# Attention of a two-layer decoder as eight pipelined jobs

## The chip, the cores and the metric

The kernel runs on one core of a Trainium2 chip. The metric is the device time of one execution in microseconds (us). The kernel before takes 456.91 us, the median of three runs (456.37 to 457.36).

## The reference

A decoder of two layers works on x of 8 batches x 128 tokens x 128 features, with a context of 77 rows per batch. Layer 0 is self attention, cross attention and a mixture of eight experts; layer 1 a windowed sparse attention, a plain cross attention and a quantised feed-forward part. Each sublayer is followed by a residual sum and a layer norm. The change touches the first two sublayers only:

```python
q = (x @ Wq.T).reshape(B, S, H, Hd)          # H = 16 heads of Hd = 8
k = (x @ Wk.T).reshape(B, S, H, Hd)
v = (x @ Wv.T).reshape(B, S, H, Hd)
energy = jnp.einsum('bqhd,bkhd->bhqk', q, k)
attn = jax.nn.softmax(energy / jnp.sqrt(jnp.float32(D)), axis=-1)
out = jnp.einsum('bhqk,bkhd->bqhd', attn, v).reshape(B, S, D)
x1 = layernorm(x + out)
# cross attention: q from x1, k and v from the context (77 keys), biases, an output projection
x2 = layernorm(x1 + cross_attention(x1, ctx) @ Wo + bo)
```

## The kernel before

All instructions are written by hand, one stream per engine, and each stream is executed in order; semaphores join them. The order of the work is the order of the code.

Batches go in pairs (p = 0, 1); PAIRS is 4. A *share* (class `Share`, L354) is one pair of batches of one kind, self or cross, and passes these steps:

- TensorE projects keys and queries (`project`, L660) into PSUM banks; ScalarE copies their high parts to bf16 (`keep_high`, L1115), VectorE subtracts them to leave the low parts (`split_self`, L1368); for cross attention VectorE first adds the biases (`add_bias`, L1377) and GpSimd makes the low parts (L498). Values likewise (L684, L1133, L1384). A head's 8 features, high and low parts and a row for the maximum fill 32 partitions, so four heads share 128.
- `max_scores` (L695) computes the scores into banks 0 to 3, VectorE takes the row maxima (`row_maxes`, L1390), TensorE turns them (`turn_maxes`, L713) and VectorE subtracts them from the queries (`lower_queries`, L1398).
- `exp_scores` (L723) computes the scores again, transposed, into the same banks 0 to 3; ScalarE takes the exponentials (`exps_of`, L1139). The upper halves of the f32 numbers serve as high parts; the low parts come from GpSimd for rows j = 0, 1 (`low_probs`, L485) and from VectorE for j = 2, 3 (`split_probs`, L1404).
- `weigh` (L739) multiplies them by the values, 64 matmuls for each batch; VectorE divides by the sums (L1419, L1426). For cross attention the result is turned and projected (L754, L759). Then come the residual sum (L1445, L1451), statistics, a power on GpSimd (L482) and the apply (L1365), which leaves x1 or x2.

The bank of a share is 4 + p for self and 6 + p for cross (`OWN`, L319); self keys are projected into banks 6 and 7 (`SELF_KEYS`, L320). `rounds` (L382) sets the order: a round with the self share of pair 0 alone, a hardware loop of three rounds, each with the self share of pair t + 1 and the cross share of pair t, and a round with the last cross share alone. In a round all projections and maxima of both shares come first, then exponentials and weighing of both. Inputs are loaded in the loop as their buffers come free (`load_inputs`, L412); x2 is copied by GpSimd to its place (L511) and stored from there (L427).

After the attention come the router, the experts and layer 1, which the change doesn't touch but for a semaphore's name, for storage that is shared with the attention, and for x2 being read once it is written in place.

## Time and profile before

| what | value |
|---|---|
| median of three runs | 456.91 us |
| the profiled execution: its own time | 457.7 us |
| its span | 455.9 us |
| TensorE busy | 291.5 us (64%) |
| VectorE busy | 320.1 us (70%) |
| ScalarE busy | 168.7 us (37%) |
| GpSimd busy | 185.9 us (41%) |
| attention, first projection to last apply | 10.5 to 178.95 us |

The profiled execution's own time is 1.8 us longer than its span, which covers what the trace records from its first instruction to its last. Busy times are shares of that span. In the names of the rows PE is TensorE, PEld its weight loads, DVE VectorE, ACT ScalarE, POOL GpSimd and SP SyncE, a queue of DMAs. An arrow names output and input. Idle time in brackets stands with what ended it.

### The profile page before, as it was taken

How to read it: one execution, taken by the hardware profiler on the slowest of the kernel's cores; microseconds unless marked ns; L12 is line 12 of the kernel's file. 1: busy time of each engine (PE TensorE's matmuls, PEld its weight loads, DVE VectorE, ACT ScalarE, POOL GpSimd, SP SyncE). 2: the span in 40 equal slices, each digit the busy share in tenths (PEclk: the TensorE clock that was granted, in tenths of full speed). 3: DMA queues.
4: the chain of work that ended last, by engine and by line, in shares of the span. 5: the costliest groups of instructions: out<-in, count | busy, mean ns of one | idle time of the engine just before them, and what ended most of it. 6: DMA issues, size and time to landing. Idle time of an engine off the chain costs nothing.

```text
span 455.9 us, 10401 instructions
## 1 busy us (share of the span) xinstructions
PE 291.5 (64%) x3613; PEld 235.3 (52%) x3613; DVE 320.1 (70%) x1383; ACT 168.7 (37%) x316; POOL 185.9 (41%) x256
## 2 busy tenths in 40 slices
PE   0579599779868658269950576377866786575322
PEld 0458378559646546149850254356754575464001
DVE  0678777886886573875006546999999999636685
ACT  0334352253443331023320257356655564122341
POOL 5041372364344541077750414556655555101001
PEclk9958656755955755569995658666777665565555
DMA  7700000100010000024612000000000000000001
GB/s 282 241 14 12 20 4 13 30 12 12 0 30 0 23 1 24 1 57 143 185 61 93 0 1 3 1 2 2 1 0 0 0 0 1 0 1 0 1 0 46
DMA packets 13616, 15.01 MB, mean 33 GB/s; under 512 B 3663, under 2 KB 10425, under 8 KB 13459
## 3 DMA queue, kind: packets, MB, share of 16 engines
q1 hardware_dynamic: 12563, 12.75, 8.9%
q0 software_dynamic: 1024, 1.89, 1.4%
q8 instruction: 16, 0.26, 0.2%
q14 instruction: 13, 0.11, 0.1%
HBM read 11.18 MB, written 3.67 MB: 33 GB/s over the span
## 4 chain that ended last, share of the span: by engine, by line
DVE 39%; PE 30%; issue 13%; POOL 8%; ACT 4%; DMA 3%; SPq 1%; DVEq 1%; POOLq 0%; ACTq 0%
DVE hT L1757 11%; DVE best L1755 9%; PE bank L680 6%; POOL parts_all L490 5%; PE bank L893 4%; DVE self_max L1394 3%; PE bank L906 3%; PE bank L842 2%; PE bank L938 2%; DMA wa<-pack_a 1%; PE bank L763 1%; PE bank L762 1%; DVE h_max L1865 1%; DVE x_all L1684 1%; PE bank L748 1%
## 5 line engine op out<-in xcount | busy, mean ns | idle before, releaser
L1757 DVE MATCH_REPLACE8 hT<-best,hT 128x96 f32<-128x96 f32 x192 | 44.0, 241 | 0.0
L490 POOL TENSOR_TENSOR parts_all<-probs_odd 128x512 bf16<-128x512 f32 (+1 forms) x16 | 20.0, 1269 | 44.6 <-ACT probs_odd L1146 44.6
L1001 PE MATMUL bank<-wa,kept 128*96 128x128 f32 x64 | 13.5, 380 | 34.3 <-DVE kept L1767 34.3
L1755 DVE MAX8 best<-hT 128x8 f32<-128x96 f32 x192 | 32.9, 243 | 0.0
L680 PE MATMUL bank<-xT_in,wa 128*128 128x128 f32 x128 | 24.1, 374 | 10.5 <-DMA wa<-pack_a 10.5
L1146 ACT ACTIVATE probs_odd<-bank 128x512 f32<-128x512 f32 (+1 forms) x32 | 16.4, 596 | 34.2 <-PE bank L734 34.2
L1001 PEld LDWEIGHTS bank<-wa,kept 128*96 128x96 f32 x64 | 10.1, 173 | 36.5 <-DVE kept L1767 36.2
L538 POOL TENSOR_TENSOR rstd<-var,neg_half 128x4 f32<-128x4 f32 x8 | 8.2, 1031 | 50.5 <-DVE var L1678 50.5
L680 PEld LDWEIGHTS bank<-xT_in,wa 128*128 128x128 f32 x128 | 23.4, 287 | 10.5 <-issue 10.5
L1010 PEld LDWEIGHTS bank<-vw,hid 96*32 96x32 f32 x512 | 23.4, 155 | 8.6 <-ACT hid L1266 8.6
L1010 PE MATMUL bank<-vw,hid 96*32 96x17 f32 x512 | 24.3, 216 | 5.6 <-ACT hid L1266 5.6
L524 POOL DMA_INDIRECT uT<-xb_dram,pair x16 | 17.8, 1110 | 18.2 <-issue 17.6
L1409 DVE TENSOR_TENSOR parts_all<-probs_all 128x512 bf16<-128x512 f32 (+1 forms) x16 | 21.2, 1366 | 5.5 <-ACT probs_all L1146 5.5
L490 POOL TENSOR_TENSOR parts_all<-probs_all 128x512 bf16<-128x512 f32 (+1 forms) x16 | 22.2, 1408 | 6.2 <-ACT probs_all L1146 6.2
L1266 ACT ACTIVATE hid<-bank 96x512 f32<-96x512 f32 x16 | 9.3, 592 | 33.9 <-PE bank L1001 33.9
L587 POOL TENSOR_TENSOR parts_all<-best,probs_all 128x768 f32<-128x768 f32 x8 | 11.9, 1486 | 23.1 <-DVE best L1755 23.1
L1394 DVE TENSOR_REDUCE self_max<-bank 128x4 bf16<-128x512 f32 x32 | 19.9, 688 | 0.6 <-PE bank L708 0.6
L498 POOL TENSOR_TENSOR cross_qT<-q_full,cross_q_high 128x512 bf16<-128x512 f32 x8 | 9.1, 1157 | 25.8 <-ACT cross_q_high L1127 25.7
L1409 DVE TENSOR_TENSOR parts_all<-probs_odd 128x512 bf16<-128x512 f32 (+1 forms) x16 | 14.7, 960 | 6.6 <-ACT probs_odd L1146 6.6
L530 POOL DMA_INDIRECT y_dram<-k_all,pair x16 | 15.8, 987 | 7.2 <-issue 4.6
L893 PE MATMUL bank<-xbT,w_in 128*128 128x256 f32 x64 | 17.5, 421 | 1.9 <-ACT xbT L1198 0.9
L1666 DVE COPY k_all<-bank 128x256 f32<-128x256 f32 x8 | 3.4, 424 | 21.2 <-PE bank L906 21.2
(324 smaller groups left out, 1032.6 us busy)
## 6 DMA issues: line engine op xcount, KB each, us to landing
w_in<-w SPq DMA_DIRECT2D x16, 256.0 KB, 2.8
wb<-pack_b SPq DMA_DIRECT2D x1, 1405.5 KB, 9.2
y_dram<-x3T_all SPq DMA_DIRECT2D x2, 512.0 KB, 6.5
xb_dram<-x_all SPq DMA_DIRECT2D x16, 64.0 KB, 1.6
got_all<-y_dram SPq DMA_DIRECT2D x2, 512.0 KB, 4.3
wa<-pack_a SPq DMA_DIRECT2D x1, 776.0 KB, 6.2
wa<-pack_a SPq DMA_DIRECT2D x1, 641.5 KB, 4.5
xT_in<-x_cols SPq DMA_DIRECT2D x8, 64.0 KB, 1.9
```

What stands on the lines that cost most here:

```text
L490: g.tensor_tensor(p_low[at][j][0:K], probs[at][j][0:K], p_high[at][j][0:K], ALU.subtract).then_inc(S("probs01_ready"), 1)
L524: g.indirect_dma_start(out=xb_all[:, e, h, :], out_offset=None, in_=xb_dram, in_offset=bass.IndirectOffsetOnAxis(ap=pair[:, e, h:h + 1], a ...
L530: g.indirect_dma_start(out=y_dram, out_offset=bass.IndirectOffsetOnAxis(ap=pair[:, e, h:h + 1], axis=0), in_=yb_all[:, e, h, :], in_offset ...
L680: last = mm(bank[dst_bank][:, gi * width:(gi + 1) * width], w[:, gi * P:(gi + 1) * P], src[:], start=True, stop=True)
L893: last = mm(bank[2 + 2 * p + c // 2][:, (c % 2) * CAP:(c % 2 + 1) * CAP], w1_in[p][:, c * P:(c + 1) * P], xbT[p][:], start=True, stop=True)
L1001: last = pe.transpose(bank[3 + h][0:SEEN, i * P:(i + 1) * P], kept[p][:, 4 * h + i, :], ident)
L1010: last = mm(bank[5][32 * q:32 * q + 32, h * (HE + 1):(h + 1) * (HE + 1)], keptT[:, q // 2 * 4 + gi * 2 + q % 2, 32 * j:32 * j + 32], vw[p] ...
L1146: sc.activation((probs_all, probs_odd)[at][0:K, j * G * T:(j + 1) * G * T], bank[j][0:K, :], ACT.Exp, scale=SCALE[share.a]).then_inc(S("ex ...
L1394: v.tensor_reduce(maxes[a][p][:, :, 32 * j + MAXROW], bank[j][:, 0:G * K].rearrange("q (g k) -> q g k", g=G), AX.X, ALU.max).then_inc(S("m ...
L1409: v.tensor_tensor(p_low[at][j][0:K], probs[at][j][0:K], p_high[at][j][0:K], ALU.subtract).then_inc(S("probs23_ready"), 1)
L1755: step = v.max(best[p][:, r, i, :], src[:, i, :])
L1757: step = v.match_replace(work[p][:, i, :], best[p][:, r, i, :], src[:, i, :], TAKEN)
```

## The change

Attention becomes eight jobs, in the order self 0, self 1, cross 0, self 2, cross 1, self 3, cross 2, cross 3 (`ORDER`). The streams are unrolled: ten stages, and in stage i the job i (y) is projected and its maxima taken, while the job i - 1 (x) has its exponentials taken and is weighed, and the job i - 2 (z) gets its layer norm. Within a stage the instructions of x and y alternate. Each job projects keys, queries and values into one bank per batch, 4 + p or 6 + p by turns, so that the queries are projected when the keys have been split. Banks 0 and 1 serve the scores for maxima, banks 2 and 3 those for exponentials, each for two rows j at a time. All inputs are loaded at the start into storage that is used later, and x2 is written in place without GpSimd's copy.

TensorE's stage is the last function of this extract.

```diff
-        OWN = {"self": (4, 5), "cross": (6, 7)}
-        SELF_KEYS = (6, 7)
+        OWN = ((4, 5), (6, 7))
...
+            for b in (0, 1):
+                sp.dma_start(xT_all[:, b * T:(b + 1) * T], x_cols[b]).then_inc(S("xT_loaded"), 16)
             sp.dma_start(wa[:, 0:COLS_A["wq2"][0]], pack_a[:, 0:COLS_A["wq2"][0]]).then_inc(S("wa_loaded"), 16)
+            sp.dma_start(xT_all[:, 2 * T:TOK].rearrange("d (b t) -> d b t", b=B - 2), x_cols[2:B].rearrange("b d t -> d b t")
+                         ).then_inc(S("xT_more_loaded"), 16)
+            sp.dma_start(x_all[:], x_rows.rearrange("b t d -> t b d")).then_inc(S("x_loaded"), 16)
             sp.dma_start(wa[:, COLS_A["wq2"][0]:WIDTH_A], pack_a[:, COLS_A["wq2"][0]:WIDTH_A]).then_inc(S("wa2_loaded"), 16)
...
+                if (a, what) == ("self", "q"):
+                    pe.wait_ge(S("self_k_ready"), job.n(p))
...
+            def max_scores(job, p, j0):
+                if j0 == 0:
+                    pe.wait_ge(S(f"{job.a}_q_ready"), job.n(p))
+                    pe.wait_ge(S(f"{job.a}_k_ready"), job.n(p))
+                if job.i + p + j0 > 0:
+                    pe.wait_ge(S("max_ready"), job.before(p) * 4 + j0)
+                for gi in range(G):
+                    for j in (j0, j0 + 1):
+                        rows = slice(32 * j, 32 * j + 32)
+                        last = mm(bank[j % 2][:, gi * job.K:(gi + 1) * job.K], job.qT(p)[rows, gi, :],
+                                  job.kT(p)[rows, gi, :], start=True, stop=True)
...
+            def stage(z, x, y):
+                if x:
+                    exp_scores(x, 0, 0)
+                if y:
+                    if z:
+                        pe.wait_ge(S(f"{z.a}_sum_done"), z.n(1))
+                    for p in (0, 1):
+                        if y.a == "cross":
+                            turn_x1(y, p)
+                    for p in (0, 1):
+                        project(y, "k" if y.a == "self" else "q", p)
+                if x:
+                    exp_scores(x, 0, 2)
+                if y:
+                    project(y, "q" if y.a == "self" else "k", 0)
+                    project(y, "q" if y.a == "self" else "k", 1)
+                if x:
+                    weigh(x, 0, 0)
+                    exp_scores(x, 1, 0)
+                if y:
+                    project_values(y, 0)
+                    project_values(y, 1)
+                    max_scores(y, 0, 0)
+                if x:
+                    weigh(x, 0, 2)
+                    exp_scores(x, 1, 2)
+                if y:
+                    max_scores(y, 0, 2)
+                if x:
+                    weigh(x, 1, 0)
+                if y:
+                    max_scores(y, 1, 0)
+                if x:
+                    weigh(x, 1, 2)
+                if y:
+                    max_scores(y, 1, 2)
+                if x and x.a == "cross":
+                    turn_attention(x, 0)
+                    turn_attention(x, 1)
+                if y:
+                    turn_maxes(y, 0)
+                if x and x.a == "cross":
+                    output_projection(x, 0)
+                    output_projection(x, 1)
+                if y:
+                    turn_maxes(y, 1)
```

VectorE's stream for one self job of two batches, from its query splits to its divides, is this in the kernel before (its first round):

```order
L1373 TENSOR_TENSOR self_qT<-bank,self_q_high 128x512 x2
L1394 TENSOR_REDUCE self_max<-bank 128x4 x8
L1387 TENSOR_TENSOR self_v_low<-bank,self_v_high 128x16x8 x2
L1402 TENSOR_TENSOR self_qT<-self_qT,bank 128x512 x2
L1409 TENSOR_TENSOR parts_all<-probs_odd 128x512 x2
L1409 TENSOR_TENSOR parts_all<-probs_all 128x512 x2
L1419 RECIPROCAL self_rec<-bank 128x16 x2
L1426 TENSOR_TENSOR attn<-bank,self_rec 128x128 x2
```

In the changed kernel the same stretch of the stage in which self pair 2 (128 keys) is projected beside the exponentials of cross pair 0 (77 keys) reads:

```order
L1317 TENSOR_TENSOR qT<-bank,q_high 128x512 x2
L1330 TENSOR_TENSOR v_low<-bank,v_high 128x16x8 x2
L1336 TENSOR_REDUCE max<-bank 128x4 x2
L1350 TENSOR_TENSOR parts_all<-probs_odd 77x512 x2
L1336 TENSOR_REDUCE max<-bank 128x4 x2
L1358 RECIPROCAL cross_rec<-bank 128x16
L1336 TENSOR_REDUCE max<-bank 128x4 x2
L1358 RECIPROCAL cross_rec<-bank 128x16
L1362 TENSOR_TENSOR got_all<-bank,cross_rec 128x128 x2
L1336 TENSOR_REDUCE max<-bank 128x4 x2
L1344 TENSOR_TENSOR qT<-qT,bank 128x512
```

Query splits, low values and maxima of one job now alternate with the low probabilities (parts_all), reciprocals and divides of another, and the eight maxima have come apart into four twos.

ScalarE's stream for a self job before, in the first round (high parts of keys, queries and values, then exponentials):

```order
L1130 ACTIVATE self_k_high<-bank,wa 128x512 x2
L1127 ACTIVATE self_q_high<-bank,wa 128x512 x2
L1136 ACTIVATE self_v_high<-bank 128x16x8 x2
L1146 ACTIVATE probs_odd<-bank 128x512 x4
L1146 ACTIVATE probs_all<-bank 128x512 x4
```

And in the changed kernel in the same stage as above (self pair 2 beside cross pair 0):

```order
L1094 ACTIVATE probs_all<-bank 77x512 x2
L1078 ACTIVATE k_high<-bank,wa 128x512 x2
L1094 ACTIVATE probs_all<-bank 77x512 x2
L1075 ACTIVATE q_high<-bank,wa 128x512 x2
L1094 ACTIVATE probs_odd<-bank 77x512 x2
L1084 ACTIVATE v_high<-bank 128x16x8 x2
L1094 ACTIVATE probs_odd<-bank 77x512 x2
L1122 ACTIVATE a2T<-bank 128x128 x2
```

The exponentials of one job stand in twos between the high parts of the next one: the high values come behind three twos of exponentials, and the copies a2T of the turned cross attention stand last.

## Rows read from the trace of the kernel before

**Rows 1.** Busy time of the engines by stretch: us, busy (instructions), granted clock, DMA share, GB/s.
```profile
10.50:36.90 26.40, 18.10 (x255) 16.11 (x256) 17.12 (x35) 9.57 (x17) 6.50 (x6) 0.70 0.38 126
36.90:75.30 38.40, 31.25 (x492) 25.91 (x491) 29.86 (x69) 15.62 (x33) 16.67 (x18) 0.63 0.05 11
151.20:178.95 27.75, 20.48 (x261) 16.28 (x261) 15.57 (x35) 8.71 (x19) 10.57 (x12) 0.62 0.04 11
10.50:178.95 168.45, 127.51 (x1962) 104.67 (x1962) 122.28 (x273) 62.94 (x130) 67.50 (x71) 0.64 0.10 30
```

**Rows 2.** TensorE's timeline: start and length in us, instruction, idle before.
```profile
24.82 0.64 PE L734 MATMUL bank<-self_qT,self_kT 32*128 32x128 bf16 x16 [0.45 <-DVE self_qT L1402]
...
66.22 0.77 PE L762 MATMUL bank<-wa,a2T 128*128 128x128 f32 x2
...
70.87 3.35 PE L680 MATMUL bank<-xT_in,wa 128*128 128x128 f32 x14
...
78.69 2.05 PE L680 MATMUL bank<-x1T,wa 128*128 128x128 f32 x16 [0.26 <-ACT x1T L1113]
...
163.41 0.68 PE L734 MATMUL bank<-cross_qT,cross_kT 32*77 32x128 bf16 x16
```

**Rows 3.** The chain that ended last: start and length in us, what.
```profile
69.17 0.12 PE bank L748
```

**Rows 4.** ScalarE's timeline, first job and a round.
```profile
12.64 1.28 ACT L1130 ACT_TABLE_LOAD   x1 [12.64 <-PE bank L680]
...
72.98 0.78 ACT L1130 ACTIVATE self_k_high<-bank,wa 128x512 bf16<-128x512 f32 x1 [6.03 <-PE bank L680]
74.69 0.78 ACT L1130 ACTIVATE self_k_high<-bank,wa 128x512 bf16<-128x512 f32 x1 [0.93 <-PE bank L680]
...
92.93 2.05 ACT L1146 ACTIVATE probs_odd<-bank 77x512 f32<-77x512 f32 x4 [5.91 <-PE bank L734]
```

**Rows 5.** VectorE's timeline, first job, a round and the last job.
```profile
20.54 2.49 DVE L1394 TENSOR_REDUCE self_max<-bank 128x4 bf16<-128x512 f32 x4 [0.56 <-PE bank L708]
...
71.01 0.26 DVE L1419 RECIPROCAL self_rec<-bank 128x16 f32<-128x16 f32 x1 [1.35 <-PE bank L751]
...
78.38 2.48 DVE L1394 TENSOR_REDUCE self_max<-bank 128x4 bf16<-128x512 f32 x4
...
89.82 1.64 DVE L1394 TENSOR_REDUCE cross_max<-bank 128x4 bf16<-128x308 f32 x4
...
171.67 0.26 DVE L1419 RECIPROCAL cross_rec<-bank 128x16 f32<-128x16 f32 x1 [0.82 <-PE bank L751]
171.97 0.49 DVE L1426 TENSOR_TENSOR got_all<-bank,cross_rec 128x128 f32<-128x128 f32 x2
```

**Rows 6.** VectorE by line: duration ns min/median/max, first and last start.
```profile
L1409 DVE TENSOR_TENSOR parts_all<-probs_odd x16: 679/720/1528, 27.0 to 166.3; 128x512 bf16<-128x512 f32 x8, 77x512 bf16<-77x512 f32 x8
L1409 DVE TENSOR_TENSOR parts_all<-probs_all x16: 691/1520/1528, 29.1 to 169.2; 128x512 bf16<-128x512 f32 x8, 77x512 bf16<-77x512 f32 x8
...
L1365 DVE TENSOR_SCALAR x<-got_all,cross_mv,cross_rstd x8: 336/341/346, 73.7 to 178.6; 128x128 f32<-128x128 f32 x8
```

**Rows 7.** GpSimd's timeline, powers and low queries of a round.
```profile
110.72 1.05 POOL L482 TENSOR_TENSOR cross_rstd<-cross_var_eps,neg_half 128x1 f32<-128x1 f32 x2 [4.68 <-DVE cross_var_eps L1472]
...
120.13 2.27 POOL L498 TENSOR_TENSOR cross_qT<-q_full,cross_q_high 128x512 bf16<-128x512 f32 x2 [6.70 <-ACT cross_q_high L1127]
```

**Rows 8.** TensorE by stretch: us, busy (instructions), granted clock, DMA share, GB/s.
```profile
68.00:70.00 2.00, 2.00 (x38) 0.50 0.00 0
76.00:78.00 2.00, 1.39 (x27) 1.00 0.00 0
...
86.00:88.00 2.00, 2.00 (x27) 0.50 0.09 19
```

**Rows 9.** The start: the chain that ended last, then the DMA rate by stretch.
```profile
4.02 6.25 DMA wa<-pack_a
...
8.00:10.00 2.00, 0.00 (x0) 1.00 0.97 410
```

More of the change, by code:

```diff
@@ L341, in decoder_kernel @@
         COLS4 = [slice(0, TOK // 2), slice(TOK // 2, TOK)]
-        def turned(name, t, p):
-            before, per, which = TURNS[name]
-            return t * per + (before + 2 * which + p + 1)
         HIGH = {"self": {"q": (2, 1), "k": (0, 1), "v": (4, 1)}, "cross": {"q": (0, 1), "k": (2, 1), "v": (4, 1)}}
@@ L382, in rounds, with before, done @@
-        def rounds(engine, round_of):
-            round_of(Share("self", 0, 1, 1), None)
-            with engine.Fori(0, PAIRS - 1) as t:
-                round_of(Share("self", t + 1, t * 4 + 3, t * 4 + 5),
-                         Share("cross", t, t * 4 + 5, t * 4 + 3, beside=1))
-            round_of(None, Share("cross", PAIRS - 1, 4 * PAIRS - 1, 4 * PAIRS - 1))
+            def before(self, p):
+                return self.i * 2 + p
+            def done(self, p):
+                return self.i * 2 + (p + 1)
@@ L390, in _, with stages @@
+        ORDER = [("self", 0), ("self", 1), ("cross", 0), ("self", 2), ("cross", 1), ("self", 3), ("cross", 2), ("cross", 3)]
+        JOBS = [Job(i, a, u) for i, (a, u) in enumerate(ORDER)]
+        def stages(stage):
+            known = [None, None] + JOBS + [None, None]
+            for i in range(len(JOBS) + 2):
+                stage(known[i], known[i + 1], known[i + 2])
         @block.sync
         def _(sp):
-            sp.dma_start(xT_in[0][:], x_cols[0]).then_inc(S("xT_loaded0"), 16)
@@ L713, in turn_maxes @@
[L713 to L728 removed]
+                    mm(out_v, cT_all[:, b, :], A("wv2"), start=True, stop=False)
@@ L752, in weigh @@
-                    last.then_inc(S("weighed"), 1)
-            def turn(name, n, src, bank_no, rows=P):
-                pe.wait_ge(S(f"{name}_ready"), n)
-                pe.transpose(bank[bank_no][0:rows, 0:P], src, ident).then_inc(S("turned"), 1)
+                        out_h = bank[job.own[p]][:, h * (HD + 1):(h + 1) * (HD + 1)]
+                        mm(out_h, p_high[p][j][0:K, gi, :], job.v_high(p)[0:K, h, :], start=True, stop=False)
+                        mm(out_h, p_high[p][j][0:K, gi, :], job.v_low(p)[0:K, h, :], start=False, stop=False)
@@ L1109, in _, with keep_high @@
             sc = nc.scalar
-            def copy_turned(name, t, p, dst, bank_no, rows=P):
-                act.wait_ge(S("turned"), turned(name, t, p))
-                sc.activation(dst, bank[bank_no][0:rows, 0:P], ACT.Copy).then_inc(S("turned_copied"), 1)
-            def keep_high(share, what, p):
-                a, n = share.a, share.n(p)
-                dst = (q_high if what == "q" else k_high)[a][p]
+            def keep_high(job, what, p):
+                a, n = job.a, job.n(p)
                 if a == "self":
@@ L1179, in _ @@
             act.wait_ge(S("wa_loaded"), 16)
-            rounds(act, attention_round)
+            stages(stage)
             def copy4(name, dst, banks, rows=P, halves=(0, 1)):
@@ L1549, in _ @@
             dve.wait_ge(S("wa2_loaded"), 16)
-            dve.wait_ge(S("pool_consts"), 20)
-            chain = {"self": Steps("self_step", 8), "cross": Steps("cross_step", 6)}
-            rounds(dve, attention_round)
+            dve.wait_ge(S("pool_consts"), 18)
+            chain = {"self": Steps("self_step"), "cross": Steps("cross_step")}
+            stages(stage)
             dve.wait_ge(S("wb_loaded"), 16)
```

639 lines of the change are left out of this document (250 added, 389 removed).

## The prediction

> **What bounds the kernel now.** First the busy time by stretch [rows 1]: a lone self round of 26.4 us, three rounds of some 38 us that each take one self and one cross pair of batches, and a lone cross round of 27.75. Over all 168.45 us TensorE is busy for 127.51 and VectorE for 122.28. Neither is full, so neither bounds alone: what counts is how the in-order streams wait for each other. Then the engines' timelines, for lengths and for the distance from one start to the next [rows 2 to 7], and last the granted clock [rows 8].
>
> The lengths that I use. A projection for one batch takes 1.71 us at 1.2 GHz (74.69 against 72.98 on ScalarE), its result coming 2.1 after its start at 70.87; at 2.4 GHz two of them take 2.05 [rows 2, 4]. Half of a batch's exponent scores (16 matmuls) takes 0.56, the result 0.62 to 0.68 [rows 2]; the 64 weighing matmuls 1.84 with their end (69.17 to 71.01) [rows 3, 5]. On ScalarE an exponential takes 0.6 and starts every 0.48, a high part 0.78 [rows 4]. On VectorE a self maximum starts every 0.60 and a cross one every 0.39 (2.48 and 1.64 for four), a refill of scores costs 0.56, reciprocal to end of both divides 0.7 to 0.8 [rows 5]. A low part of the probabilities takes VectorE 0.68 alone and 1.52 while GpSimd makes its own [rows 6]. A bias or a split is 0.6 like the maximum of the same width.
>
> **The change part by part.** *Start.* TensorE starts when the second part of the weights has landed, 10.27 us [rows 9]. Ahead of it in the queue 205 KB of inputs become 896 KB. At the 410 GB/s of 8 to 10 us 691 KB are 1.7 us; the bounds are 0 (it is issued a microsecond earlier) and twice that, should the short pieces move at half the rate. I take 1.8: TensorE starts at 12.3.
>
> *Stage 0* (self, alone). From 10.51 to the first exponent scores at 24.82 it takes 14.3 us now [rows 2]. Keys and queries now share one bank per batch, so the queries are projected after the keys are copied and split: 2.1 + 1.28 table load + 0.78 [rows 4] + 0.6, with the steps from engine to engine, puts the first query projection 5.0 in, where two key projections back to back would be over at 3.4: +1.5. Maxima scores have two banks in place of four, so three refills in place of one: 2 x 0.56 = +1.1. Values wait for the queries: +0.3. 17.2 us, over at 29.5.
>
> *A middle stage, self beside cross* (two of them); the clock starts with its first exponent scores. TensorE: scores 0.56, keys to 2.27 and 3.98, scores to 4.54, queries to 7.05 (from 5.8 at 2.4 GHz, as the clock rose some 5 us after projections began at 70.87 [rows 2, 8]). ScalarE: two exponentials to 1.75, high keys to 3.4 and 5.1, two exponentials to 6.2, high queries to 7.1 and 8.0. VectorE: key splits to 5.8, two lowerings to 7.1, query splits to 8.7. Here the three engines queue for each other: the high values stand on ScalarE behind two exponentials, whose scores TensorE makes only after the queries and half of the weighing (8.3), so the first comes at 9.8 and VectorE has waited 1.1 for it. Then VectorE: low values to 10.2, maxima 1.2, lowering 1.3, maxima 1.2, reciprocal and refill 0.6, maxima 1.2, reciprocal and divides 0.7, maxima 1.2: 17.6. TensorE meanwhile turns the attention (copied at 17.4), and the output projections, 2.95 at 1.2 GHz (66.22 to 69.17 [rows 2, 3]), stand ahead of the last turning of maxima: the next stage starts at 20.9. *Self beside self* (one stage) has no output projection: 17.6 + 0.8 = 18.4.
>
> *Cross beside self* (two whose x1 is old, one whose x1 is made in the stage). Turn and copy behind two exponentials: 2.15; queries to 5.55; biases to 6.55, high parts to 7.3; only then exponentials to 8.4; VectorE's lowering meets GpSimd's low queries (1.13 each [rows 7]), 0.5 lost: 9.65; key biases to 10.45, high keys 11.15, exponentials 12.2, high values 12.6. Then 0.45 + maxima 3.1 + lowering 1.75 (GpSimd makes its own beside it) + refills, reciprocals and divides 1.7: 19.6, and the next stage at 20.4. Where x1 is new, two powers on GpSimd (1.05 [rows 7]) and the applies come ahead of the turn: +1.1, 21.5. *Cross beside cross*: that and 2.5 for the output projections: 24.0.
>
> *The seven*: 18.4 + 21.5 + 2 x 20.9 + 2 x 20.4 + 24.0 = 146.5, mean 20.9.
>
> *The last cross job alone.* From scores at 163.41 to the end of the last apply (178.6 + 0.34) it is 15.5 now [rows 2, 6]. With two score banks its sixteen exponentials go in pairs of 1.7 with refills, and low parts on both engines meet: 12.3 to the last reciprocal, from which it is 7.3 to the end today (171.67 [rows 5]): 19.5.
>
> End of attention: 12.3 + 17.2 + 146.5 + 19.5 = 195.5 against 178.95. Behind it a copy by GpSimd goes from the path: -0.4. The rest of the program is as it was. Hence +16.1 on the profiled execution's 457.7: 473.8. The median of the runs shown is 0.8 below that execution: I forecast 473 us. Costed at nothing: the input loads, which go from the rounds (whole rounds hid them), and the register instructions of the loops (in the first round, which has none, four maxima take 2.49, in the loop 2.48 [rows 5]).
>
> Both ends for a stage: without any wait VectorE needs 122.28 less what contention adds (16 x 0.04 + 16 x 0.84 = 14.1 by the medians [rows 6]), over eight jobs: 13.5. With all four lowerings contended and half of that on the path it is 20.9 + 1.7 = 22.6. I take the walk, since each of its waits has a queue to its name, and it lies nearer the upper end. Break-even is a mean stage of 18.6 us (178.95 + 0.4 - 12.3 - 17.2 - 19.5, by seven).
>
> **A rule that speaks the other way.** The clock was 0.50 while TensorE was busy for 2.00 of 2.00 us with output projections and weighing (68 to 70), 1.00 at 76 to 78 after a run of projections, and 0.50 again at 86 to 88 [rows 8]. The Trainium skill, page TensorE: Matmul & The Clock Gate, section Part 1: The HAM clock gate, says that "the default state is throttled, and activity releases the throttle". By that rule fewer idle gaps would hold 2.4 GHz; by the rows, occupation with narrow matmuls was not enough. What it would give is (a).
>
> **The rivals.** *(a) 2.4 GHz nearly throughout.* Projections of 1.0 in place of 1.7 per batch bring the values of the self-beside-cross stage to 7.7 in place of 9.8, and output projections some 1.3 shorter end it at 17.6; cross-beside-self at 18.8. Seven stages are then 130.5, stage 0 and the last job 0.8 shorter: the end at 178.7, 456 us, within 3 us of no change. For it: TensorE's gaps become short. Against: 68 to 70 us.
>
> *(b) VectorE stays fed, the faster side.* If TensorE and ScalarE run far enough ahead over a stage's boundary that high values and score refills are there when VectorE asks, the mean stage is half-way from 13.5 to 20.9: 17.2, so 26 us less than my sum, 447; with no wait at all 421. It decides once the low values of a self stage come before 7.5 in place of 9.8. For it: VectorE idles 8.5 of 38.4 us in a round today [rows 1], and projections now run beside maxima of another job. Against: ScalarE's stream puts exponentials ahead of the high values, and each pair of banks is refilled only when drained.
>
> *(c) Contention on all lowerings, and a late start* (13.9): 7 x 1.7 + 1.6 more, 487.
>
> *(d) Start and drain eat exactly what the stages win*: 457.
>
> **How the numbers follow.** Forecast 0.62 (its own range 463 to 484), (a) 0.13, (b) 0.15, (c) 0.07, (d) 0.03. About 0.2% (0.9 us) is what a measurement of this kernel tells from no change. Faster: (b), 0.06 of (a): 0.21. Same: 0.03 of (a) and 0.02 of (d): 0.05. Slower: forecast, (c), 0.04 of (a), 0.01 of (d): 0.74. The range begins at 450, so that (a) is in and most of (b) out, and ends at 486.
>
> **What would show it.** The last attention apply at about 195 (now 178.95); stages of 18 to 24 us, the longest cross beside cross; VectorE waiting for ScalarE's high values near 9.8 in a self stage and 12.6 in a cross one; TensorE waiting for maxima before each second half of their scores; output projections still 2.95, ahead of the turned maxima; VectorE's busy time in attention down from 122 to about 112 and its idle time up. I am wrong if the mean stage is under 18.6: then the clock stands at 1.00 through the projections (a), or the values come early (b). If TensorE starts before 11 or after 14, the term of the start is off.

## The result and the profile after

The changed kernel takes 483.47 us (median of 4 runs, 482.86 to 484.43), the kernel before 457.13 beside it: slower by a factor of 1.057 (95% interval 1.0524 to 1.0613), or 26.3 us. The forecast was 473, with a range of 450 to 486. The profiled execution took 483.03 us with a span of 481.2, where span and time before were 455.9 and 457.7. So the sum of 473.8 is 9.2 short. Two places hold nearly all of that: attention, which ends at 197.46 in place of the 195.5 of the sum, and a part of the program that the change did not touch.

First the busy time by stretch of the changed kernel (columns as in [rows 1], whose last row the last row here answers): stage 0, the first stage whose x1 is new, a self stage beside a cross job, the cross job beside a cross job, the last job alone, and all of attention.

```profile
11.76:29.43 17.67, 10.05 (x76) 7.88 (x77) 8.93 (x15) 4.66 (x7) 0.00 (x0) 0.81 0.56 210
47.65:71.43 23.78, 18.97 (x243) 15.72 (x244) 13.89 (x36) 7.96 (x16) 8.89 (x10) 0.50 0.01 2
71.43:92.45 21.02, 18.60 (x246) 15.60 (x247) 15.82 (x36) 7.94 (x16) 5.08 (x6) 0.66 0.01 2
153.29:179.74 26.45, 22.23 (x252) 18.34 (x252) 14.46 (x36) 8.41 (x18) 8.83 (x10) 0.50 0.00 1
179.74:197.46 17.72, 12.60 (x180) 9.66 (x179) 9.47 (x28) 5.39 (x11) 6.12 (x8) 0.50 0.06 16
11.76:197.46 185.70, 147.90 (x1961) 121.02 (x1961) 118.56 (x273) 64.46 (x130) 55.80 (x64) 0.62 0.07 26
```

VectorE is busy for 118.56 us (122.28 before), but in 185.70 us in place of 168.45. TensorE's busy time grew from 127.51 to 147.90 with the same matmuls: part of the same work now runs at the lower clock (a matmul of the cross queries takes 420 ns in the mean, 309 before). Look at the granted clock, third number from the end: 0.50 in both stages whose x1 is new, 0.66 in the stage between them.

The head and the end of the same self stage on VectorE (as [rows 5]):

```profile
73.20 0.35 DVE L1310 TENSOR_SCALAR x<-y_sum,self_mv,self_rstd 128x128 f32<-128x128 f32 x1
73.71 1.05 DVE L1310 TENSOR_SCALAR x<-y_sum,self_mv,self_rstd 128x128 f32<-128x128 f32 x1 [0.16 <-POOL self_rstd L456]
74.93 0.69 DVE L1317 TENSOR_TENSOR kT<-bank,k_high 128x512 bf16<-128x512 f32 x1 [0.17 <-ACT k_high L1078]
76.63 0.69 DVE L1317 TENSOR_TENSOR kT<-bank,k_high 128x512 bf16<-128x512 f32 x1 [1.01 <-ACT k_high L1078]
...
81.23 0.49 DVE L1330 TENSOR_TENSOR v_low<-bank,v_high 128x128 bf16<-128x128 f32 x2 [0.99 <-ACT v_high L1084]
...
90.57 0.29 DVE L1380 TENSOR_TENSOR got_all<-bank,x 128x128 f32<-128x128 f32 x1 [0.42 <-PE bank L735]
92.02 0.29 DVE L1380 TENSOR_TENSOR got_all<-bank,x 128x128 f32<-128x128 f32 x1 [1.16 <-PE bank L735]
```

The low values stand at 81.23, 9.8 after the stage's start at 71.43, as forecast; in the cross stage that follows they stand 12.2 after its start, near the 12.6 of the forecast. On TensorE the end of the self stage reads (as [rows 2]):

```profile
89.07 0.74 PE L734 MATMUL bank<-wa,a2T 128*128 128x128 f32 x2
89.74 0.79 PE L735 MATMUL bank<-wa,ones_row 1*128 1x128 f32 x2
90.46 0.80 PE L734 MATMUL bank<-wa,a2T 128*128 128x128 f32 x2
91.19 0.79 PE L735 MATMUL bank<-wa,ones_row 1*128 1x128 f32 x2
91.91 0.61 PE L689 MATMUL bank<-ident_bf,max 128*128 128x128 bf16 x4
92.45 0.40 PE L703 MATMUL bank<-qT,kT 32*128 32x128 bf16 x4
```

The output projections take 2.9 us and the turned maxima stand behind them, as forecast. The waits of VectorE (us in total, times, longest), those of attention and one more:

```profile
DVE kT L1317 <- ACT k_high L1078: 15.1, 7, 9.4
DVE v_low L1330 <- ACT v_high L1084: 14.5, 10, 2.5
...
DVE q_full L1323 <- PE bank L653: 8.7, 8, 2.3
DVE got_all L1380 <- PE bank L735: 8.3, 8, 2.2
...
DVE best L1659 <- issue: 7.0, 4, 2.4
```

The last of these is new. It is not in attention but in the window loop of layer 1, whose code is the same in both kernels. VectorE's timeline at the end of the loop's first turn, changed kernel:

```profile
336.72 0.96 DVE L1671 SCALAR_TENSOR_TENSOR kept<-hT,parts_all 128x768 f32<-128x768 f32 x1
340.03 0.90 DVE L1659 MAX8 best<-probs_all 128x8 f32<-128x96 f32 x5 [2.35 <-issue]
342.16 0.58 DVE L1659 MAX8 best<-probs_all 128x8 f32<-128x96 f32 x3 [1.23 <-issue]
```

and the kernel before at the same place:

```profile
318.81 1.09 DVE L1767 SCALAR_TENSOR_TENSOR kept<-hT,parts_all 128x768 f32<-128x768 f32 x1
319.83 1.36 DVE L1755 MAX8 best<-probs_all 128x8 f32<-128x96 f32 x8
```

Read where each gap falls: between the last instruction of a turn and the first of the next, with nothing named to wait for, 2.35 + 1.23 = 3.6 us. It comes again at the end of the second turn, at 368.9, with 3.4. The distance from the same instruction of the kernel before is 18.25 us at the router and 17.9 when the loop begins; after the first gap it is 21.5, after the second 25.15. Hence the 25.3 us of the span are 18.5 from attention, 7.2 from two gaps, and -0.4 from the rest.

### The profile page after: what moved, and what is told of

It is laid out like the page before. It is cut to its first block, busy times and chain, and to the rows that moved or that the text cites. A ratio compares the mean times of both kernels' runs of the same rounds, so it can differ in the third digit from the quotient of the medians.

```text
span 481.2 us, 9972 instructions
## 1 busy us (share of the span) xinstructions
PE 311.8 (65%) x3613; PEld 252.1 (52%) x3613; DVE 316.7 (66%) x1383; ACT 170.1 (35%) x316; POOL 173.3 (36%) x246
## 4 chain that ended last, share of the span: by engine, by line
DVE 41%; PE 38%; issue 8%; ACT 5%; DMA 3%; POOL 3%; SPq 0%; DVEq 0%; POOLq 0%; ACTq 0%
DVE hT L1661 11%; PE bank L653 9%; DVE best L1659 8%; DVE max L1336 4%; PE bank L847 3%; PE bank L860 3%; DVE parts_all L1350 3%; PE bank L703 2%; PE bank L679 2%; PE bank L796 2%; DMA wa<-pack_a 2%; PE bank L892 2%; PE bank L735 1%; DVE h_max L1769 1%; PE bank L716 1%
## 5 line engine op out<-in xcount | busy, mean ns | idle before, releaser
L1336 DVE TENSOR_REDUCE max<-bank 128x4 bf16<-128x512 f32 (+1 forms) x64 | 34.5, 583 | 5.8 <-PE bank L679 5.7
L1094 ACT ACTIVATE probs_all<-bank 128x512 f32<-128x512 f32 (+1 forms) x32 | 17.2, 587 | 47.3 <-PE bank L703 47.3
L653 PE MATMUL bank<-x_all,wa 128*128 128x128 f32 x128 | 24.1, 362 | 13.3 <-DMA wa<-pack_a 11.8
L653 PEld LDWEIGHTS bank<-x_all,wa 128*128 128x128 f32 x128 | 22.1, 268 | 14.7 <-issue 12.6
L719 PE MATMUL bank<-v_low,parts_all 128*128 128x9 bf16 (+1 forms) x256 | 29.1, 168 | 0.0
L718 PE MATMUL bank<-v_high,parts_all 128*128 128x9 bf16 (+1 forms) x256 | 29.1, 168 | 0.0
L679 PE MATMUL bank<-kT,qT 32*128 32x128 bf16 (+1 forms) x256 | 16.3, 258 | 17.9 <-DVE max L1336 17.8
L719 PEld LDWEIGHTS bank<-v_low,parts_all 128*128 128x128 bf16 (+1 forms) x256 | 25.9, 101 | 0.0
L718 PEld LDWEIGHTS bank<-v_high,parts_all 128*128 128x128 bf16 (+1 forms) x256 | 25.9, 101 | 0.0
L463 POOL TENSOR_TENSOR parts_all<-probs_all 128x512 bf16<-128x512 f32 (+1 forms) x16 | 16.3, 1038 | 25.3 <-ACT probs_all L1094 25.3
L498 POOL DMA_INDIRECT uT<-xb_dram,pair x16 | 17.7, 1106 | 18.6 <-DVE pair L1526 14.3
L1094 ACT ACTIVATE probs_odd<-bank 128x512 f32<-128x512 f32 (+1 forms) x32 | 17.2, 589 | 12.7 <-PE bank L703 12.6
```

The costliest lines, as they stand in the source:

```text
L463: g.tensor_tensor(p_low[p][j][0:job.K], probs[p][j][0:job.K], p_high[p][j][0:job.K], ALU.subtract).then_inc(S("probs01_ready"), 1)
L498: g.indirect_dma_start(out=xb_all[:, e, h, :], out_offset=None, in_=xb_dram, in_offset=bass.IndirectOffsetOnAxis(ap=pair[:, e, h:h + 1], a ...
L653: last = mm(bank[job.own[p]][:, gi * width:(gi + 1) * width], w[:, gi * P:(gi + 1) * P], src, start=True, stop=True)
L679: last = mm(bank[j % 2][:, gi * job.K:(gi + 1) * job.K], job.qT(p)[rows, gi, :], job.kT(p)[rows, gi, :], start=True, stop=True)
L718: mm(out_h, p_low[p][j][0:K, gi, :], job.v_high(p)[0:K, h, :], start=False, stop=False)
L719: last = mm(out_h, p_low[p][j][0:K, gi, :], job.v_low(p)[0:K, h, :], start=False, stop=True)
```

## The experiments

**Where the loop's code lies.** The edit, in VectorE's stream ahead of its first wait on the second part of the weights:

```diff
             v.tensor_copy(ident_bf[:], ident).then_inc(S("ident_bf_ready"), 1)
+            for _ in range(170):
+                dve.sem_inc(S("pad"), 1)
```

> The changed kernel with 170 semaphore instructions put into VectorE's stream ahead of its first wait, where it idles: they move the code of its window loop of layer 1 by 170 places and change nothing else. Theory A (code): the two gaps of 3.6 us at the back edges of that loop in the changed kernel (2.35 and 1.23 us with nothing to wait for, twice) come from where the loop's code lies, since VectorE's stream has 968 instructions in place of 874 and the loop begins at 529 in place of 435. The Trainium skill, page Runtime: NRT & Kernel Launch, section Instruction fetch mechanics, says that code is fetched in blocks of 256 instructions of which two are held, and that a taken branch to a block no longer held stalls. If the loop (211 instructions) crosses a block's boundary now and did not before, a shift of 161 to 181 puts it into one block again: both gaps go, 483.5 becomes 476.2. Theory B (the gaps come from transfers or from what the other engines do at that time): 483.5 stays. If the padding delays the start: + up to 1 us.

Measured 484.19 us, which alone would speak for theory B. The trace says otherwise. There is no gap in the loop; a new one stands at the start, as the 170 instructions took 16.1 us (95 ns each) and not the few that I had allowed. VectorE's timeline of this kernel, its first work and the same back edge:

```profile
22.07 1.29 DVE L1317 TENSOR_TENSOR kT<-bank,k_high 128x512 bf16<-128x512 f32 x2 [16.09 <-issue]
...
345.11 1.21 DVE L1673 SCALAR_TENSOR_TENSOR kept<-hT,parts_all 128x768 f32<-128x768 f32 x1
346.24 1.37 DVE L1661 MAX8 best<-probs_all 128x8 f32<-128x96 f32 x8
```

Attention ends 8.2 later, at 205.63, and the last turn of the loop only 1.3 later: 6.9 came back. The same edit with 94 in the kernel before:

> The kernel before with 94 semaphore instructions in the same idle place: its window loop then begins at the same place in VectorE's stream (529) as in the changed kernel. Theory A (code): it gets the two gaps of 3.6 us, 457.1 becomes 464.3. The loop of rounds moves as well, from 44 to 152 to 138 to 246, and may cross a boundary: then a gap more at each of its back edges, each up to 3.6. Theory B: 457.1 stays.

Measured 463.76 us, ratio 1.0116 (1.0068 to 1.0164): +6.6, with two pairs of gaps where there were none. VectorE's timeline of it:

```profile
318.81 1.16 DVE L1769 SCALAR_TENSOR_TENSOR kept<-hT,parts_all 128x768 f32<-128x768 f32 x1
321.94 1.06 DVE L1757 MAX8 best<-probs_all 128x8 f32<-128x96 f32 x6 [1.96 <-issue]
324.04 0.42 DVE L1757 MAX8 best<-probs_all 128x8 f32<-128x96 f32 x2 [1.04 <-issue]
```

The loop of rounds got no gap. And with 20:

> The changed kernel with only 20 such instructions, a control. Theory A (code): the loop still crosses the boundary, both gaps of 3.6 us stay, 483.5 stays within 1 us. If any shift removed the gaps (a matter of alignment, or of when the loop is reached), 476.

The control came out against me: 474.84 us (one run), both gaps gone, attention ending at 197.12 as in the changed kernel. So the place of the code decides, as theory A says: at 529 in VectorE's stream there are gaps in both kernels, at 435, 549 and 699 there are none. What is fetched during the gap can be seen in the DMA queues between 336 and 343 us, first of the changed kernel, then of the one with 20 more instructions:

```profile
q14 instruction: 4, 0.03, 1.5%
```

```profile
DMA packets 0, 0.00 MB, mean 0 GB/s; under 512 B 0, under 2 KB 0, under 8 KB 0
```

So instructions are loaded again at the back edge of the kernel with gaps, four packets in these 7 us, and none in the kernel without. Over the whole execution this queue has 24 packets in each kernel here that has the gaps, and 13 to 15 in those that have none. My rule for which places are bad was wrong. The Trainium skill, page Runtime: NRT & Kernel Launch, section Instruction fetch mechanics, tells of blocks of 256 instructions of which two are held, and of a stall when a branch goes to one no longer held. The gaps and these packets agree with such a stall. Mere crossing of a boundary does not explain them. The loop has 211 instructions; if it crosses a boundary when it begins at 529 and not at 549, that boundary lies between the two, and so inside the loop that begins at 435; the next one, 256 further on, lies inside the loop that begins at 699. Neither has a gap. They run about 110 instructions past the boundary, the bad one about 200 past its own; that this is what decides is a guess that no run tested.

**The bank that keys and queries share.** The second projection of a job goes to the two banks of the maxima, and the values wait only for the first:

```diff
-                if (a, what) == ("self", "q"):
-                    pe.wait_ge(S("self_k_ready"), job.n(p))
+                if (a, what) in SECOND and job.i:
+                    pe.wait_ge(S("max_ready"), job.i * 8)
...
+        SECOND = (("self", "q"), ("cross", "k"))
+        def at_bank(job, what, p):
+            return p if (job.a, what) in SECOND else job.own[p]
```

> The changed kernel with the second projection of a job (queries of a self job, keys of a cross job) in the two banks of the maxima scores, which are free until the job's first maxima, in place of the job's own bank: it need no longer wait until VectorE has drained the first projection, and the values wait only for the first. Theory C (the round trip TensorE to ScalarE to VectorE to TensorE through one bank per batch bounds the head of a stage): stage 0 loses the 1.5 us that I had costed, the seven stages 0.7 each where TensorE waited for the query split (79.5 in place of 78.8): together -6, 477. Theory D (VectorE's order and TensorE's 1.2 GHz bound the stage, the values stand behind two exponentials anyway): only stage 0 moves, -1.5, 482. If the denser projections let the clock rise earlier, the gain is larger than -6.

Measured 480.65 us, ratio 1.0494 to before (1.0446 to 1.0542). Attention ends at 191.81, 5.65 earlier, which is the sum that theory C gives. Its parts are other ones: stage 0 lost 1.0 in place of 1.5, the stages self beside self and self beside cross lost 0.7 to 0.8, the two with a new x1 1.8 and 1.55, and the cross stages with an old x1 grew by 0.6 (table below). The whole gained half of the 5.65. The other half is found in the experts' part, with TensorE's clock. Two stretches of this kernel, then the one of the changed kernel that answers the first (us, busy times, clock, DMA):

```profile
217.00:220.00 3.00, 3.00 (x8) 2.37 (x9) 2.86 (x11) 0.60 (x1) 2.29 (x2) 0.50 0.16 44
220.00:223.00 3.00, 3.00 (x18) 2.80 (x17) 2.32 (x6) 0.87 (x2) 2.30 (x3) 0.62 0.13 40
```

```profile
223.00:226.00 3.00, 3.00 (x24) 2.82 (x23) 2.86 (x13) 1.47 (x3) 2.39 (x3) 1.00 0.18 44
```

The one at 217 and the one at 223 both start 25 us behind the end of attention. The changed kernel is at 2.4 GHz there and this one still at 1.2; its experts end 3.1 us later, measured from the end of attention. In the other traces below, too, this distance differs by some 3 us. The end of attention is therefore the better measure of what an edit does to attention.

**What stands on the path.** First the output projection without its bias row:

```diff
-                mm(own, a2T[p][:], A("wo"), start=True, stop=False)
-                mm(own, ones_row[:], A("bo", 1), start=False, stop=True).then_inc(S("wo_done"), 1)
+                mm(own, a2T[p][:], A("wo"), start=True, stop=True).then_inc(S("wo_done"), 1)
```

> The changed kernel without the matmul that adds the bias row to the output projection of a cross job (left out: the bias of that projection). It takes 0.79 us of TensorE at 1.2 GHz, twice in each of the four cross jobs. Theory E (the output projections stand on the path, since TensorE makes them ahead of the last turning of maxima and VectorE waits for them): attention ends 4 x 1.58 = 6.3 us earlier, at 191.1 in place of 197.46, the whole 477.2 if nothing behind attention changes. Theory F (they lie beside the maxima and the low queries of the other job): attention ends within 1.5 us of 197.46, only the last job's 1.58 gone.

Measured 479.07 us, attention's end at 191.43: theory E, though the sum hides swings (table below). The stages with an output projection lost 1.9, 2.1, 4.1 and 1.75, while stage 0 and the stage that begins at 91.9 took 1.7 and 2.3 more.

Second the inputs of later jobs, moved in SyncE's queue behind `wa2`:

> The changed kernel with the inputs of the later jobs (one transfer of 393 KB, one of 524 KB) behind the second part of the weights in SyncE's queue, in place of ahead of it. Theory G (they are what delays TensorE's start): the start goes from 11.76 to 10.5, its time in the kernel before, and attention ends 1.25 earlier, at 196.2. Theory H (the start is set by the issue and the latency of the weights' transfer): start stays at 11.5 or later. If stage 0 or the first sum then waits for the inputs: attention ends at 197.5 or later although TensorE starts earlier.

Measured 480.82 us (one run). TensorE starts at 8.17, 3.6 earlier, but attention ends only 1.9 earlier: stage 0 took 19.4 us in place of 17.67, as its query projections took 3.8 us where they had taken 2.05. Theory G holds with both sizes wrong.

Third, two kernels that do less. One leaves out the lower half of the numbers in the key and query projections:

```diff
+                def top(ap):
+                    return ap.bitcast(BF16).rearrange("p (n two) -> p n two", two=2)[:, :, 1]
...
-                    last = mm(bank[job.own[p]][:, gi * width:(gi + 1) * width], w[:, gi * P:(gi + 1) * P], src,
+                    last = mm(bank[job.own[p]][:, gi * width:(gi + 1) * width], top(w[:, gi * P:(gi + 1) * P]), top(src),
```

> The changed kernel with key and query projections that read only the upper half of each number of weights and inputs (left out: the lower half, so one pass of the matmul in place of four); everything else waits and runs as it did. Theory M (a stage is a head that TensorE bounds with its projections at 1.2 GHz, and a tail that VectorE bounds; they come one behind the other, so that the overlap wins nothing): the pair of first projections (3.8 us at 72.0 to 75.8 of the trace) and the second pair (3.0) shrink to about 0.5 each and each of seven stages loses 3 to 5 us, attention ends at 165 to 175 in place of 197.46. Theory N (the order of exponentials, splits and copies on ScalarE and VectorE sets the head, TensorE only fills it): less than 1 us per stage, 190 or later. It also prices the rival of the forecast in which the clock stays at 2.4 GHz: half of what is won here.

Measured 474.36 us (one run), attention's end at 186.41, between the theories and nearer to N. Stages with an old x1 moved little (21.0 to 20.0 and 19.9 to 20.0); stage 0 lost 2.0, self beside self 1.2 and the two with a new x1 3.2 each. The clock column needs care here. The record shows 1.00 throughout attention, yet its output projections take what they take at 0.50. Stretch and timeline of this kernel:

```profile
82.00:84.00 2.00, 2.00 (x9) 1.53 (x7) 1.46 (x3) 0.18 (x1) 0.00 (x0) 1.00 0.03 8
```

```profile
82.09 0.74 PE L736 MATMUL bank<-wa,a2T 128*128 128x128 f32 x2
82.76 0.79 PE L737 MATMUL bank<-wa,ones_row 1*128 1x128 f32 x2
```

The durations are those of the lines from 89.07 on above, where the changed kernel's record reads 0.50. By them TensorE ran at 1.2 GHz through the whole of attention. In the stages with a new x1 it does so in both kernels, and there the edit is worth 3.2; in the others, where the clock rises in the changed kernel, what the shorter projections won was partly given back.

The other leaves out half of the keys in the maxima:

```diff
-                                    bank[j % 2][:, 0:G * job.K].rearrange("q (g k) -> q g k", g=G), AX.X, ALU.max
+                                    bank[j % 2][:, 0:G * job.K].rearrange("q (g k) -> q g k", g=G)[:, :, 0:job.K // 2], AX.X, ALU.max
```

> The changed kernel with maxima taken over only the first half of the keys (left out: the other half), so 64 or 38 columns of each group in place of 128 or 77: 0.35 us in place of 0.65, eight in a job. Theory M (the tail of a stage is bound by VectorE and its refills): up to 8 x 0.3 = 2.4 us less in a self job, 1.2 in a cross one, attention ends some 12 us earlier, at 185. Theory N (VectorE waits for scores and turned values anyway): within 4 us of 197.46.

Measured 473.01 us (one run), attention's end at 187.72, near theory M. But two stages, the cross ones with an old x1, became 1.6 longer although they had less to do. Stretches of this kernel in the first of them, and in the first stage with a new x1 (the last row); then the changed kernel in the first of the two:

```profile
88.00:90.00 2.00, 2.00 (x16) 1.74 (x15) 0.96 (x2) 0.72 (x1) 1.20 (x2) 0.50 0.34 95
94.00:96.00 2.00, 2.00 (x38) 1.48 (x35) 0.38 (x1) 1.90 (x4) 1.30 (x2) 0.50 0.00 0
...
52.00:54.00 2.00, 2.00 (x50) 1.98 (x49) 1.20 (x2) 1.25 (x3) 1.25 (x2) 1.00 0.00 0
```

```profile
98.00:100.00 2.00, 2.00 (x24) 1.90 (x24) 0.69 (x1) 1.21 (x3) 1.57 (x2) 1.00 0.03 8
```

Here the clock stayed at 0.50 where it had risen in the changed kernel, and rose where it had not. That made the clock the next suspect.

**Keys first, values first.** On top of the kernel with the divided banks, a cross job projects its keys ahead of turning x1, and 20 padding instructions remove the gaps (the second kernel also moves the values and their high parts ahead of the second batch's exponentials):

```diff
-                        if y.a == "cross":
-                            turn_x1(y, p)
-                    for p in (0, 1):
-                        project(y, "k" if y.a == "self" else "q", p)
+                        project(y, "k", p)
...
-                    project(y, "q" if y.a == "self" else "k", 0)
-                    project(y, "q" if y.a == "self" else "k", 1)
+                    for p in (0, 1):
+                        if y.a == "cross":
+                            turn_x1(y, p)
+                    project(y, "q", 0)
+                    project(y, "q", 1)
```

> The kernel with the second projection in the maxima's banks, in which attention ended at 191.81, and now in a cross job the keys, which need no x1, are projected first and x1 is turned and the queries projected second; 20 semaphore instructions ahead of VectorE's stream keep the window loop of layer 1 free of its gaps. Theory I (a stage in which x1 is new is 2 to 4 us longer than one with an old x1, since applies, turn and copy come ahead of every projection): these two stages, 22.0 and 24.9 us there, lose 2 us each, attention ends near 187.8, the whole 480.65 - 7.2 - 4 = 469.5. Theory J (these stages are longer because TensorE stays at 1.2 GHz in them, whatever comes first): attention stays near 191.8, the whole 473.5. The clock behind attention adds up to 3 us of either sign to the whole, so attention's end decides.

> As the kernel with the keys projected first, and now the values are projected ahead of the first half of the weighing, and ScalarE makes their high part ahead of the exponentials of the second batch. Theory K (my forecast's queue: high values stand on ScalarE behind two exponentials and VectorE waits 1.0 us for them in each of seven stages): attention ends 7 us earlier than with the keys first alone. Theory L (the exponentials that come later cost as much, since the weighing then delays the reciprocals and the last exponentials): within 2 us of it.

Measured 471.96 (ratio 1.0316, 1.0247 to 1.0385) and 472.95 us; attention ends at 192.63 and 193.87, later than the 191.81 that they start from. The first stage with a new x1 loses 0.4, but both cross stages with an old x1 grow by 1.1. Theory J is nearer than I. Theory K's gain is not seen in the second kernel: VectorE's wait for high values falls from 11.7 to 5.2 us, that for scores rises from 5.5 to 9.5 and for the exponentials of the second batch from 7.1 to 9.3. That is theory L. Both kernels, whose loop begins at 549, are free of the gaps.

**The clock itself.** Five idle matmuls while TensorE waits for x1 (1.69 us for the first batch, 0.69 for the second), in the two stages whose x1 is new:

```diff
+                    fresh = z and y.a == "cross" and (z.a, z.u) == ("self", y.u)
...
+                        if fresh:
+                            for k in range((4, 1)[p]):
+                                mm(bank[y.own[1]][:, 0:P], A("wq2")[:, 0:P], xT_all[:, 0:T], start=True, stop=True)
                         if y.a == "cross":
                             turn_x1(y, p)
```

> The changed kernel with five idle projection matmuls (0.43 us each at 1.2 GHz, their results are overwritten) in each of the two stages whose x1 is new: four while TensorE waits for the first x1 (1.69 us at 48.3, 1.63 at 153.9) and one while it waits for the second (0.69 and 0.67). Nothing else is changed. Theory Q (the clock): these are the only middle stages in which the granted clock stayed at 0.50 throughout, since TensorE had stood still at their head, and that is what makes them 23.8 and 26.5 us long, 2.3 and 2.5 over my forecast. With the waits filled the clock rises in them as in the others, and each loses 1.5 to 3 us: attention ends 3 to 6 us earlier, at 191.5 to 194.5. In a kernel with smaller maxima, where the clock rose in the first of them and did not in two others, the first was 3.1 shorter, and those two 1.6 longer although their maxima were cheaper. Theory R (the chain of x1, turn, copy and projection makes them long, the clock is a side effect): attention ends at 197.5, or up to 1 us later.

Measured 481.45 us, attention's end at 195.65. The two stages by stretch in this kernel and in the changed one:

```profile
52.00:54.00 2.00, 1.82 (x9) 1.52 (x9) 1.05 (x1) 0.55 (x2) 2.00 (x3) 0.52 0.00 0
54.00:56.00 2.00, 2.00 (x24) 1.78 (x23) 1.02 (x2) 0.50 (x1) 0.04 (x1) 1.00 0.04 8
160.00:162.00 2.00, 2.00 (x24) 1.79 (x23) 1.16 (x2) 1.27 (x2) 0.69 (x1) 1.00 0.00 0
```

```profile
52.00:54.00 2.00, 2.00 (x11) 2.00 (x11) 0.69 (x1) 0.00 (x0) 0.00 (x0) 0.50 0.00 0
56.00:58.00 2.00, 2.00 (x11) 2.00 (x11) 1.02 (x1) 1.43 (x3) 1.16 (x1) 0.50 0.04 8
64.00:66.00 2.00, 2.00 (x59) 1.80 (x55) 0.99 (x3) 1.09 (x2) 0.00 (x0) 0.50 0.03 8
160.00:162.00 2.00, 2.00 (x15) 1.62 (x15) 0.69 (x1) 1.01 (x3) 1.15 (x1) 0.50 0.00 0
```

In both stages the clock rose, and they lost 2.8 and 2.7 us: 23.78 to 20.99 and 26.45 to 23.76. Theory Q holds for them. That it was the filling and not a shift in time is supported by the traces in which the first of these stages is left as it was: in the changed kernel, in those without bias row, with later inputs, and with 20 and with 170 more instructions it begins anywhere from 45.75 to 55.45, and each time its mean clock is 0.50 and it takes 23.8 us.

The end of attention moved by only 1.8, as other stages were longer. Stage 0, which is untouched and starts at the same 11.8, took 19.04 in place of 17.67, and the next one 0.7 more; the cross stage that begins at 132 had a mean clock of 0.50 and took 22.19 in place of 19.91.

**All stages side by side**, in us, from one start of the exponent scores to the next (S: self, X: cross, N: x1 new; the job whose projections and maxima are made stands first, then the one whose exponentials are):

| | start | S | S/S | XN/S | S/X | X/S | S/X | X/S | XN/X | last | end |
|---|---|---|---|---|---|---|---|---|---|---|---|
| forecast | 12.3 | 17.2 | 18.4 | 21.5 | 20.9 | 20.4 | 20.9 | 20.4 | 24.0 | 19.5 | 195.5 |
| changed | 11.76 | 17.67 | 18.22 | 23.78 | 21.02 | 19.89 | 21.04 | 19.91 | 26.45 | 17.72 | 197.46 |
| banks | 11.34 | 16.66 | 17.44 | 22.00 | 20.31 | 20.51 | 20.37 | 20.56 | 24.90 | 17.72 | 191.81 |
| no bias row | 11.30 | 19.40 | 18.23 | 23.78 | 19.17 | 22.19 | 18.98 | 20.04 | 22.37 | 15.97 | 191.43 |
| short projections | 12.21 | 15.68 | 17.02 | 20.61 | 19.95 | 20.02 | 19.94 | 20.03 | 23.23 | 17.72 | 186.41 |
| half maxima | 11.74 | 15.32 | 16.70 | 20.69 | 19.52 | 21.52 | 19.51 | 21.53 | 23.47 | 17.72 | 187.72 |
| filled | 11.78 | 19.04 | 18.92 | 20.99 | 20.50 | 20.05 | 20.70 | 22.19 | 23.76 | 17.72 | 195.65 |

Each row is one execution, the profiled one. Put beside the mean granted clock of each stage, the table prices the clock without any edit. In the kernel without bias row and in the filled one, the two stages of the kind X/S hold the same instructions. The one whose mean clock is 0.67 took 20.04 and 20.05 us, the one at 0.50 took 22.19 in both: 2.1 us for a missed rise. The two stages of the first of these kernels also begin alike, with 0.72 us of waiting on TensorE ahead of the same projections, so a wait at the head is not all that decides. Nor is filling the only way to a rise: without it, the mean clock was 0.64 to 0.66 in both new-x1 stages of the kernels with divided banks and with half maxima, and in the last one of the kernel without bias row. What else decides was not found.

**The input loads in the kernel before.** The same kind of edit to the loads, made to the kernel before, whose pipeline stays as it was:

```diff
+            sp.dma_start(wa[:, COLS_A["wq2"][0]:WIDTH_A], pack_a[:, COLS_A["wq2"][0]:WIDTH_A]).then_inc(S("wa2_loaded"), 16)
             for p in (0, 1):
                 sp.dma_start(x_in[p][:], x_rows[p]).then_inc(S(f"x_loaded{p}"), 16)
                 sp.dma_start(cT_in[p][:], ctx_cols[p]).then_inc(S(f"cT_loaded{p}"), 16)
-            sp.dma_start(wa[:, COLS_A["wq2"][0]:WIDTH_A], pack_a[:, COLS_A["wq2"][0]:WIDTH_A]).then_inc(S("wa2_loaded"), 16)
```

> The kernel before with its four input transfers of the first round (205 KB, rows and contexts) behind the second part of the weights in SyncE's queue. In the changed kernel the like edit let TensorE start at 8.17 in place of 11.76 and attention end 1.9 us earlier, since its first projections then ran at half their later rate. Theory G (the same here): TensorE starts at about 8.2 in place of 10.51, attention ends 1.0 to 1.9 earlier, 457.1 becomes 455.7. Theory O (the first projections just take longer and nothing is won): 457.1 within 0.4.

Measured 456.62 us beside 458.25, ratio 0.9973 (0.9948 to 0.9998): a gain of 0.3%, with an interval that ends just short of none. TensorE starts at 8.19 and attention ends at 176.19, 2.8 earlier, but the span falls only from 455.9 to 454.5. The whole is of theory G's size; attention won more than the 1.9 that G allows, and half of that is gone again behind attention.

## Why the prediction was right, and where it was short

Direction and cause: the stages are 21.5 us long in the mean (150.3 by seven), above the break-even of 18.6, and the waits stand where the prediction put them. Neither a never-idle VectorE (b) nor a steady 2.4 GHz (a) came about. What failed, by its own steps:

- *The rest of the program is as it was.* This step failed, and it is the largest miss: 7.2 us. The source was the same, the place of its code was not. Shown by the same loop with and without gaps in both kernels. That 483 is still inside the range of 450 to 486 is luck as far as this goes: none of its width was meant for such a term.
- *Where x1 is new: 21.5, and cross beside cross 24.0.* Measured 23.78 and 26.45, 4.7 us short together. The sum walked through a middle stage with a rise of the clock some 5 us after the projections begin, and made these two out of such a stage, with 1.1 us more for the new x1 and 2.5 for the output projections. In these two it never rose. Filling TensorE's 1.7 us wait for x1 brought 20.99 and 23.76, 0.5 and 0.2 under the forecast. The second apply, 1.05 us in place of the 0.34 of [rows 6] while GpSimd makes low probabilities, adds to that wait; its share was not tried.
- *Start 12.3:* 11.76. *Stage 0, 17.2:* 17.67 in the profiled execution, 19.0 to 19.4 in three others, of which one has the same code and start. Its +1.5 for the shared bank measured 1.0 from one profiled execution to the other, but the clock is in that number: with divided banks both pairs of projections ran at 1.2 GHz (6.74 us in all), and against the stages of 19.0 to 19.4, whose query projections did so too, the shared bank cost 2.4 to 2.7.
- *Self beside self 18.4, self beside cross 20.9, cross beside self 20.4:* 18.22, 21.03 and 19.9, all within 0.5.
- *The last job, 19.5:* 17.72. It reached its last reciprocal 10.6 in place of 12.3 after its start. The meeting of low parts on both engines was charged too dearly: of the four on VectorE one took the 1.5 of [rows 6], and all four together 3.6 us. The seven middle stages together took 150.3 in place of 146.5. That attention missed by 2.0 only is luck: this error of 1.8 hid nearly half of that one.
- *The copy behind attention, -0.4:* -0.27.
- *VectorE's busy time, about 112:* 118.56. Its low parts of the probabilities fell from 36.0 to 24.0 us, but the sixteen applies took 10.5 in place of 5.3, seven of them at 1.05 us each, and the maxima 1.5 more.
- Breaking the queues did not bring the gain that their waits suggest. The walk treated the shared bank, ScalarE's queue and TensorE's 1.2 GHz as one chain. Divided banks won 5.65 us; moving the values ahead won nothing, since VectorE then waited longer for scores and exponentials.

The kernel keeps every instruction of a self and a cross job. A stage begins with projections on TensorE and ends with maxima on VectorE. Making either cheaper shortened attention (by 11.1 and 9.7 us), so both stand on the path, and the overlap of two jobs did not hide one behind the other. How much of the difference of 18.5 us belongs to the pairs of score banks was not separated, as no bank is left to give back.

## What to carry to other kernels

When a change makes a stream longer or shorter, look at the loops behind it: unchanged code that has moved can gain a stall at each back edge, and a few padding instructions show whether it has. Walk the chain of a stage with the clock as a term of its own, and ask of each stage what TensorE does just before the clock should rise; filling a wait of 1.7 us at the head brought 2.8 here. Judge edits to such a stage by its own ends in the trace, since a clock that rises elsewhere gives or takes up to 3 us of the total.

## What the runs showed of the hardware

- A back edge of a VectorE loop of 211 instructions cost 3.1 to 3.6 us when the loop began at the 529th instruction of the stream, and nothing at 435, 549 or 699. During the costly ones the queue named instruction moved packets (4 in 7 us), and none otherwise.
- 170 semaphore instructions in VectorE's stream took 16.1 us, 95 ns each.
- A stage of some 20 us in which the granted clock never rose from 0.50 took 2.1 us longer than one of the same instructions in which it did (22.19 and 20.04).
- Before its first recorded fall the granted clock reads 1.00 whatever the speed. In the changed kernel the first key projections took 3.76 us and the queries behind them 2.05, both at a recorded 1.00. In the kernel with filled waits the queries took 3.4 at the same record.
- The same apply on VectorE takes 0.35 or 1.05 us, the longer one while GpSimd works on its low probabilities (at 73.64 in the changed kernel, where the apply at 73.71 takes 1.05).
